# z1 of the last eight chunks from f16 halves of the turned rows and of W1

## What was changed

For pieces 4 and 5 (chunks 8 to 15) VectorE writes the turned rows as two f16 halves into the space of the f32 copy, and `first_z` makes three f16 products per half of W1 in place of one f32 product. W1 is divided by a power of two of its largest entry, multiplied by 1024, and split into f16 halves; the power goes back in when `z1` is scaled. The largest entry over all partitions comes from one more `partition_all_reduce` on GpSimd, behind the column scale of chunk 2. VectorE waits for it ahead of the low half of chunk 3, and splits W1 there.

```diff
         z1_h = [flat(t, 0, F32).rearrange("p (c f) -> p c f", c=NC // 2) for t in (z_hi, z_lo)]
         abs_h = [flat(t, 1, BF16) for t in (z_hi, z_lo)]
         hT = at_hi[:, :, N - IT:N].bitcast(F32)
+        w1s = zT[:, 0:2 * P].rearrange("p (h n) -> p h n", h=2)
+        w1_halves = zT[:, 2 * P:4 * P].bitcast(F16).rearrange("p (s h n) -> p s h n", s=2, h=2)
+        hT_halves = at_hi[:, :, N - IT:N].rearrange("p c (s f) -> p c s f", s=2)
         tab_turned = w7s[0:CG, :, :].bitcast(BF16)
         absw = at_lo[:, NC - 1, 0:3 * P + Q].bitcast(BF16)
         slot3 = ring[:, 3, :].bitcast(F16)
...
             deviations(1)
             for c in range(NC - 5):
                 column_scale(c)
+                if c == 2:
+                    pool.wait_ge(w1_max, 1)
+                    nc.gpsimd.partition_all_reduce(w1max[:, :], red[:, 2:3], P, RMAX).then_inc(w1_max, 1)
                 if c in (0, 1, 5, 9):
                     deviations({0: 2, 1: 3, 5: 4, 9: 5}[c])
             pool_then(nc.gpsimd.partition_all_reduce(spare[:, 0:1], half[:, 0:1], P, RMAX))
...
                 dve.wait_ge(ln_pow, p + 1)
                 dve.wait_ge(z1_mm, p + 1)
                 for c in range(a, b):
-                    last = nc.vector.tensor_scalar(z1_of(c), work[:, 3, (c - a) * P:(c - a + 1) * P], rstd[:, c:c + 1],
-                                                   None, ALU.mult)
+                    src = work[:, 3, (c - a) * P:(c - a + 1) * P]
+                    if p < 4:
+                        last = nc.vector.tensor_scalar(z1_of(c), src, rstd[:, c:c + 1], None, ALU.mult)
+                    else:
+                        last = nc.vector.tensor_scalar(z1_of(c), src, rstd[:, c:c + 1], w1inv[:, 0:1], ALU.mult,
+                                                       ALU.mult)
                 last.then_inc(z1_ready, 1)
 
             def column_scale(c):
...
 
                 a, b = pieces[p]
                 dve.wait_ge(hT_mm, p + 1)
-                nc.vector.tensor_copy(hT[:, a:b, :], work01[:, 0:(b - a) * D].rearrange(
-                    "p (c f) -> p c f", c=b - a)).then_inc(hT_done, 1)
+                turned = work01[:, 0:(b - a) * D].rearrange("p (c f) -> p c f", c=b - a)
+                step(nc.vector.tensor_copy(hT_halves[:, a:b, 0, :], turned))
+                nc.vector.tensor_tensor(hT_halves[:, a:b, 1, :], turned, hT_halves[:, a:b, 0, :],
+                                        ALU.subtract).then_inc(hT_done, 1)
 
             def low_halves(c):
 
...
             def w1_maximum():
 
                 dve.wait_ge(w_first, 16)
-                nc.vector.tensor_reduce(red[:, 2:3], W1, AX.XY, ALU.max, apply_absolute_value=True)
+                nc.vector.tensor_reduce(red[:, 2:3], W1, AX.XY, ALU.max,
+                                        apply_absolute_value=True).then_inc(w1_max, 1)
+
+            def w1_in_halves():
+
+                dve.wait_ge(w1_max, 2)
+                step(nc.vector.tensor_scalar(w1inv[:, :], w1max[:, :], TINY, None, ALU.max))
+                step(nc.vector.tensor_scalar(w1inv[:, :].bitcast(I32), w1inv[:, :].bitcast(I32), EXPONENT, None,
+                                             ALU.bitwise_and))
+                step(nc.vector.reciprocal(w1rec[:, :], w1inv[:, :]))
+                step(nc.vector.tensor_scalar(w1s[:, :, :], W1, w1rec[:, 0:1], W1_ROOM, ALU.mult, ALU.mult))
+                step(nc.vector.tensor_copy(w1_halves[:, 0], w1s[:, :, :]))
+                nc.vector.tensor_tensor(w1_halves[:, 1], w1s[:, :, :], w1_halves[:, 0],
+                                        ALU.subtract).then_inc(w1_split, 1)
+                nc.vector.tensor_scalar(w1inv[:, :], w1inv[:, :], 1.0 / W1_ROOM, None, ALU.mult)
 
             def z_maximum(l, width):
 
...
                     hT_taken(5)
                 if c == 2:
                     weight_norms()
+                if c == 3:
+                    w1_in_halves()
                 if c == 2:
                     z1_scaled(3)
                 low_halves(c)
...
                     pe.wait_ge(w_first, 16)
                 else:
                     pe.wait_ge(z1_ready, p)
+                if p >= 4:
+                    pe.wait_ge(w1_split, 1)
                 for c in range(a, b):
+                    out_ = work[:, 3, (c - a) * P:(c - a + 1) * P]
                     for h in range(2):
-                        last = nc.tensor.matmul(work[:, 3, (c - a) * P:(c - a + 1) * P],
-                                                hT[:, c, h * P:(h + 1) * P], W1[:, h, :], start=h == 0, stop=h == 1)
+                        n = slice(h * P, (h + 1) * P)
+                        if p < 4:
+                            last = nc.tensor.matmul(out_, hT[:, c, n], W1[:, h, :], start=h == 0, stop=h == 1)
+                        else:
+                            hi, lo = hT_halves[:, c, 0, n], hT_halves[:, c, 1, n]
+                            nc.tensor.matmul(out_, lo, w1_halves[:, 0, h, :], start=h == 0, stop=False)
+                            nc.tensor.matmul(out_, hi, w1_halves[:, 1, h, :], start=False, stop=False)
+                            last = nc.tensor.matmul(out_, hi, w1_halves[:, 0, h, :], start=False, stop=h == 1)
                 last.then_inc(z1_mm, 1)
 
             def first_product(c, it):
```

More of the change, by code:

```diff
@@ L39 @@
 EPS = 1e-5
+W1_ROOM = 2.0 ** 10
 W3_ROOM = 2.0 ** 10
@@ L129, in adjacency_net @@
         s6 = sb("s6", [P, 1], F32)
+        w1max = sb("w1max", [P, 1], F32)
+        w1inv = sb("w1inv", [P, 1], F32)
+        w1rec = sb("w1rec", [P, 1], F32)
         mirror = sb("mirror", [P, 1], I32)
@@ L205, in adjacency_net @@
         z1_ready = sem("z1_ready")
+        w1_max = sem("w1_max")
+        w1_split = sem("w1_split")
         l1_mm = sem("l1_mm")
```

## The program it belongs to

```python
h = maximum(layernorm(x), 0)                       # x: 2048 x 256
z = h
for W in (W1, W2, W3, W4, W5, W6):                 # 256-128-128-64-128-128-256
    z = relu(adj @ (z @ W))                        # adj: 2048 x 2048
x = x + z
h = maximum(layernorm(x), 0)
a = adj + eye;  d = a.sum(1) ** -0.5
return x + relu((d[:, None] * a * d[None, :]) @ h @ W7)
```

## Where the time went without the edit

| | |
|---|---|
| median of 3 runs | 367.71 us (367.6 to 368.55) |
| profiled execution | 367.49 us |
| its span, first to last instruction | 365.5 us |
| TensorE (PE) busy | 358.0 us, 98% |
| VectorE (DVE) busy | 172.4 us, 47% |
| ScalarE (ACT) busy | 144.9 us, 40% |
| GpSimd (POOL) busy | 38.6 us, 11% |
| granted TensorE clock | 1.000 |

### Its profile

The page is one execution under the profiler, slowest core; times in us unless marked ns, Lnnn a source line. Parts: engine busy times, 40 slices in busy tenths (PEclk is TensorE's granted clock), DMA queues, the critical chain, the costliest instruction groups (busy, mean ns, idle before and its releaser), DMA issues.

```text
span 365.5 us, 4919 instructions
## 1 busy us (share of the span) xinstructions
PE 358.0 (98%) x1856; PEld 177.3 (49%) x1856; DVE 172.4 (47%) x391; ACT 144.9 (40%) x172; POOL 38.6 (11%) x85
## 2 busy tenths in 40 slices
PE   6999999999999999999999999999999999999995
PEld 5554545355444444444544444544554555545552
DVE  2687989799522154454360531156756510500102
ACT  3889899951433565545610000123142120200101
POOL 2443741100000000000003001011101000000000
PEclk9999999999999999999999999999999999999999
DMA  7976768423166556436000000000000010010101
GB/s 268 417 256 243 254 229 317 172 59 148 82 230 230 212 193 226 178 117 228 2 0 0 0 0 3 0 2 0 1 0 2 0 57 2 0 57 2 57 2 57
DMA packets 8675, 39.30 MB, mean 108 GB/s; under 512 B 848, under 2 KB 3792, under 8 KB 4560
## 3 DMA queue, kind: packets, MB, share of 16 engines
q1 hardware_dynamic: 8656, 39.03, 29.3%
HBM read 36.93 MB, written 2.10 MB: 107 GB/s over the span
## 4 chain that ended last, share of the span: by engine, by line
PE 96%; DMA 2%; DVE 1%; SPq 0%; issue 0%; ACT 0%; DVEq 0%; ACTq 0%
PE acc L1103 19%; PE acc L1104 19%; PE acc L1105 19%; PE acc L1056 15%; PE acc L1129 8%; PE acc L1134 4%; DMA ring<-in_adj_t 2%; PE work L1050 2%; PE work L1074 1%; PE acc L1146 1%; PE work L1155 1%; PE work L1153 1%; PE work L1154 1%; PE work L1036 1%; PE work L1188 1%; DVE xs L1001 0%
## 5 line engine op out<-in xcount | busy, mean ns | idle before, releaser
L1103 PE MATMUL acc<-at_lo,z_hi 128*128 128x512 f16 (+1 forms) x256 | 97.0, 379 | 0.0
L1104 PE MATMUL acc<-at_hi,z_lo 128*128 128x512 f16 (+1 forms) x256 | 97.0, 379 | 0.0
L1105 PE MATMUL acc<-at_hi,z_hi 128*128 128x512 f16 (+1 forms) x256 | 97.0, 379 | 0.0
L626 DVE SCALAR_TENSOR_TENSOR at_lo<-ring,ascale,at_hi 128x2048 f16<-128x2048 f32 x16 | 37.6, 2348 | 7.3 <-ACT at_hi L399 7.2
L1105 PEld LDWEIGHTS acc<-at_hi,z_hi 128*128 128x128 f16 x256 | 25.0, 98 | 30.2
L1103 PEld LDWEIGHTS acc<-at_lo,z_hi 128*128 128x128 f16 x256 | 25.0, 98 | 28.4 <-issue 0.4
L1104 PEld LDWEIGHTS acc<-at_hi,z_lo 128*128 128x128 f16 x256 | 25.0, 98 | 28.0
L399 ACT ACTIVATE at_hi<-ring,ascale 128x2048 f16<-128x2048 f32 x16 | 31.7, 1988 | 0.0
L1129 PE MATMUL acc<-at_hi,z_hi 128*128 128x512 f16 x128 | 31.2, 380 | 0.0
L1056 PE MATMUL acc<-ring,z_hi 128*128 128x512 f32 x64 | 29.1, 600 | 1.4 <-DMA ring<-in_adj_t 1.3
L450 ACT ACTIVATE ring<-ring 128x2048 f32<-128x2048 f32 x16 | 30.4, 1901 | 0.0
(11 more groups left out here) (227 smaller groups left out, 407.7 us busy)
## 6 DMA issues: line engine op xcount, KB each, us to landing
ring<-in_adj_t SPq DMA_DIRECT2D x16, 1024.0 KB, 4.8
ring<-in_adj SPq DMA_DIRECT2D x16, 1024.0 KB, 4.9
xs<-in_x SPq DMA_DIRECT2D x3, 512.0 KB, 14.0
out<-xs SPq DMA_DIRECT2D x3, 512.0 KB, 2.9
xs<-in_x SPq DMA_DIRECT2D x2, 256.0 KB, 4.9
tabrow<-tab_rows SPq DMA_DIRECT2D x4, 128.0 KB, 3.8
w7s<-in_w SPq DMA_DIRECT2D x1, 256.0 KB, 3.5
out<-xs SPq DMA_DIRECT2D x1, 256.0 KB, 2.2
```

The source lines that it names most:

```text
L626: nc.vector.scalar_tensor_tensor(out=at_lo[:, c, :], in0=ring[:, c % CG, :], scalar=ascale[:, c:c + 1], in1=at_hi[:, c, :], op0=ALU.mult, ...
L1103: nc.tensor.matmul(out_, zh, b, start=first, stop=False)
L1104: nc.tensor.matmul(out_, zl, a, start=False, stop=False)
L1105: return nc.tensor.matmul(out_, zh, a, start=False, stop=last)
```

## Expected

The prediction took TensorE to bound the first stage, up to 82 us. It summed 367.7 + 10.9 (gap) - 0.9 (f16 products) = 377.7 us and said 378.5 us for unpriced losses, range 374.0 to 382.5 us.

## Timing with the edit

Run time went up by 3.7%.

The kernel after takes 381.32 us (median of 5 runs, 380.85 to 382.23) against 367.60 us before: ratio 1.0369, with a 95% interval of 1.0351 to 1.0386. It is 13.7 us slower. The profiled execution took 381.32 us, its span is 378.8 us, 13.3 us more than before.

The account below looks back on a forecast made before the run.

Parts of the forecast that it names:

- The main cause: GpSimd, first stage: changing operation for the maximum delays scale 3 to 39.4 us; nearly all of 11 us becomes TensorE's gap.
- The way out: GpSimd after scale 2: 7.59 us of idle and 2.47 us ahead of and in the added maximum.
- the way back: GpSimd behind the added maximum: 6.94 us before the next plain operation; if only this were free, about 371 us.
- The clock: TensorE behind the gap: no row shows how it fares after so long a gap; no size of its own.
- The saving of the f16 products: TensorE, two groups of four chunks: 1.3 us in place of 1.78 us a group, 0.9 us saved in all.
- the longer copy and late rows: Turned rows on VectorE and row transfers: may eat the 0.9 us saving; no size of its own.
- The sum: Whole kernel: 367.7 + 10.9 - 0.9 = 377.7 us, put at 378.5 us for losses not priced singly.

## Afterwards

### Why the prediction was right, and where its sum fell short

**The main cause: right.** The kernel is slower because GpSimd goes from its plain operations to the maximum over the partitions and back again, in the middle of the column scales. The prediction said that this holds the scale of chunk 3 until 39.4 us, and that the wait passes by ScalarE's high half and VectorE's order to TensorE's transposes. The kernel after has that scale at 39.25 us, and TensorE waits 10.33 us. One such maximum that nothing reads, put alone into the kernel before, made it 379.96 us against 367.63 us, 12.3 us of the 13.7; with a constant in place of the maximum and everything else of the change kept, the kernel took 368.78 us, 1.15 us more than before. Together they are 13.5 us.

The parts of that term were sized less well than their sum, and that the sum fits is in part luck. The way out had 7.20 us of idle time and an operation of 0.38 us, where the prediction took 7.59 and 2.47 us; the way back had 8.77 us where it took 6.94. The way out was taken 2.5 us too long and the way back 1.8 us too short. GPSIMD Engine Reference, § Instruction dispatch, of the Trainium skill says that the first call of a freshly loaded GpSimd routine pays a code load of about 6 us (5.95 us measured) that no instruction in the profile shows. These traces have a longer idle time in which no instruction shows, 7.0 to 7.3 us ahead of the added maximum, and they have it at each change of operation and not once: 8.6 to 9.2 us ahead of the plain operation behind it, and 7.45 us again ahead of the next maximum of the kernel after. What GpSimd does in that time no row shows: the two queues for instructions moved 13 and 6 packets in the kernel before and in the kernel after.

**The clock: not priced by itself.** The prediction said that no row shows how TensorE fares after so long a gap, and added 0.8 us to the sum for this and other losses together. The granted clock fell from 1.00 to 0.50 while TensorE was idle, and the transposes and the next column product took 6.11 us in place of 4.36: 1.75 us on TensorE. TensorE: Matmul & The Clock Gate, § What's actually happening, of the Trainium skill has the idle array on the lower level until work releases it, and the trace agrees with 0.50 and then 0.92 and 1.00. With the maximum alone in the kernel before, filling the gap with products of ones kept the clock at 1.00 and brought 379.96 down to 378.01 us, some 1.5 us by the ratios to before. In the kernel after the same products brought almost nothing, 381.15 against 381.32 us: TensorE then waited 0.59 us for z1 and 1.6 us for rows. One slow row transfer is part of that wait for z1, and the interval of 1.4 us either way allows a smaller gain, so that the half clock costs nothing of its own there is not shown.

**The saving of the f16 products: right on TensorE, lost later.** The prediction gave 0.9 us for two groups, and each group went from 1.78 to 1.34 us. It warned that the longer copy and late rows "may eat the saving", and left it in the sum; this is the step that failed. With the maximum replaced by a constant the rest of the change is 0.33% slower (interval 0.13 to 0.52%), not 0.24% faster: 1.15 us lost in place of 0.9 us saved. In that kernel VectorE needs 2.4 us in place of 1.2 for a group's turned rows, its low halves of chunks 9 and 11 end 0.8 us later, their ring slots are loaded again as much later, and TensorE, being 0.8 us early by then, waits 0.48 and 1.08 us for rows. With VectorE's second pass over the turned rows left out as well, the kernel took 367.19 us, ratio 0.9987 (0.9973 to 1.0001), and 0.61 us of these waits was left.

**The sum.** Predicted were 10.9 - 0.9 and 0.8 for what could not be priced, 378.5 us in all. On TensorE's timeline it was 10.47 for the gap, 1.75 for the clock, 1.60 for the late rows and -0.89 for the products, with 0.33 us of a later start and 0.05 us between: 13.3 us. The later start differs from profile to profile and is not an effect of the change. The time fell into the range because that range allowed for such losses; the point missed them by 2.8 us.

The 1.60 us of late rows come with the f16 halves and not with the gap: with the constant the two waits are 1.56 us, and with the maximum alone in the kernel before there is the gap and no wait for rows. What stays open is what GpSimd does in its idle time, what the half clock costs in the very kernel after, and where the last 0.61 us of waiting for rows comes from.

### What to carry to other kernels

Look at what kind of operation an engine ran before: a short one of another kind can cost its way there and its way back. The trace of before had both as idle "issue" time where the kernel did such a change already (7.59 and 6.94 us), and they must be priced in the stage where it is put, by who waits for the next plain result. A gap on TensorE can cost more than its length: here the granted clock fell in a gap of 10.3 us, and the work behind it took 1.75 us more. And a saving on the busiest engine counts only if the engine that feeds it, here VectorE, does not pay more for it.

### What the runs showed of the hardware that was not expected

The way back from the maximum to a plain operation was the dearer half in all four runs that had it here: 8.77, 9.15, 8.81 and 8.61 us, against 7.20, 7.04, 7.25 and 7.22 us on the way out, while the two ways back in the later part of the kernel before took 6.99 and 6.94 us. What makes it longer in this stage was not tried.

A GpSimd operation on one column took 0.19 us in most places of the kernel after, but one that met VectorE's low half took 2.30 us (from 18.82 to 21.12 us, the low half from 18.72 to 21.06 us). The 2.47 us of the first maximum before looks to be of the same kind: it ended at 65.67 us, the low half beside it at 65.43 us. In the kernel with the constant and one pass the same maximum took 1.60 us and ended at 66.04 us, the low half beside it at 65.80 us, and the added maximum of the kernel after took 0.38 us where VectorE was idle.
